# Embedding look-ups and feature crossing on one core: order of tile 1's transposes, look-ups and gathers, and how many fields tile 1 looks up

## The chip, the core and the metric

The kernel runs on one core of a Trainium2 chip. Its engines are TensorE (PE, with its weight loads as PEld), VectorE (DVE), ScalarE (ACT), GpSimd (POOL) and SyncE (SP); SP, ACT and POOL start transfers. The metric is the device time of one execution in microseconds, the median of several runs. The profile is of one execution.

## What is computed

A batch of 512 rows takes 26 embeddings of 32 numbers each, crosses them in two layers and puts the result through three dense layers.

```python
e = jnp.stack([tbl_0[ids[:, 0]], ..., tbl_25[ids[:, 25]]], axis=1)        # 512 x 26 x 32
x1 = jnp.einsum('bik,bjk,hij->bhk', e, e, W1) + b1[None, :, None]         # 128 features
x2 = jnp.einsum('bik,bjk,hij->bhk', x1, e, W2) + b2[None, :, None]
z = jnp.sum(jnp.concatenate([x1, x2], axis=1), axis=-1)                   # 512 x 256
h = jnp.concatenate([z, dense_ctx], axis=1)
h = jnp.maximum(h @ W_top1 + b_top1, 0.0)
h = jnp.maximum(h @ W_top2 + b_top2, 0.0)
y = h @ W_top3
```

Everything is float32.

## The kernel before

The batch is cut into four tiles of 128 rows. Each engine has its instruction stream written out by hand; semaphores alone order the engines among each other.

*Fields.* The 26 fields are reordered and cut into three parts (`PARTS`): part 0 has fields 0 to 15, part 1 has 16 to 22, part 2 has 23 to 25. A row of an embedding reaches `rows[t]` in one of two ways. Most are gathered by POOL with an indirect DMA, one instruction per field and tile, in the order of `GATHERS` (L102): tile by tile, part 0, 1, 2. From the second tile on, three semaphores (`s_got`) take turns, and a gather waits until the one three places before it has landed. The nine fields of `SMALL` have tables small enough to be held in SBUF (`small`), and a tile looks up the first `looked(t)` of them: DVE builds a one-hot matrix from the indices (`one_hot`, tile `idb`, sent by SP per tile), PE multiplies it with the table (`look_up`, L334), DVE masks and reduces the product (`pick`, L713 and L718). `PICKED = [7, 7, 3, 3]` says how many look-up products a tile has; with 7 all nine fields are looked up, with 3 five of them. The two PSUM banks 6 and 7 take products in turn, so a look-up waits for the masking (`s_pick`) two before it. SP sends the indices of tile 3 when `s_em` shows that the last look-up of tile 1 is done (L288).

*A tile's own work.* `turn(t, part)` (DVE, L734) transposes a part of `rows[t]` into `prod`. It waits until all gathers up to that part's last one in the order of `GATHERS` have landed. ACT's `spread` (L585) turns each part into block-diagonal operands `diag`, four instructions a part; `take_factor` (L594, L596) copies parts 0 and 1 to PSUM; DVE's `lows` (L889, L892) and `lasts` (L900, L903) multiply pairs of fields in `prod` (the row products). PE's `step(t, s)` (L396, L408), four a tile, multiplies `prod` with `diag`; ACT's `evict` and DVE's `take_bands` copy the results to `t0` and `t1`. Then follow `z2` and `z2_low` (L413, L421) with the prepared weights `v0` and `v1`, `z1` (L426, L428) with `z1w`, and the dense layers 1 to 3 (L439 to L459), with ACT's `z[1]`, `z[0]`, `relu1` and `relu2` in between. `step(t, 0)` waits for all three spreads of its tile.

*Preparation, once.* PE forms products of the weights (`SETUP`, kinds fold, ctB, ctA), ACT copies them to SBUF, DVE adds them into `fold_a` and `fold_b` (`add`, L788; two signals on `s_cross`), and PE transposes these (kinds v0 and v1, L368 and L371) for ACT to copy to `v0` and `v1`. This surrounds tile 0 and the start of tile 1, and is where the change lies. There PE's stream is: the four steps of tile 0, look-ups 0 and 1 of tile 1, the transposes of `fold_a`, ten products of Z2, look-ups 2 and 3, the 16 transposes of `fold_b`, look-ups 4 and 5, `z2_low`, look-up 6, the other 16 products of Z2, then `z1` and the dense layers of tile 0, then tile 1. DVE's stream is: tile 0's row products, the one-hot of tile 1, additions into `fold_a`, then into `fold_b`, the seven picks with `z1w` (L818) behind the fourth, `turn(1, 0)` behind the sixth, `turn(1, 1)`, and tile 1's row products. `z1w` is the sum of two halves of a weight matrix.

Of the kernel before, what the change touches and what calls it, by code (L numbers as in the profile page):

```python
# [9 lines left out]
ALU = mybir.AluOpType  # L10
# [4 lines left out]
FIELDS = 26  # L15
# [70 lines left out]
PICKED = [7, 7, 3, 3]  # L86
FIRST = [sum(PICKED[:t]) for t in range(TILES + 1)]
NEEDS = [[sum(SMALL[e0] < PARTS[part][1] for e0, _ in PICKS[:n]) for part in range(3)] for n in PICKED]
# [7 lines left out]
def gathered(t, part):  # L96

    return [f for f in range(*PARTS[part][0:2]) if f not in SMALL[:looked(t)]]
# [3 lines left out]
GATHERS = [(t, part, f) for t in range(TILES) for part in range(3) for f in gathered(t, part)]  # L102
# [41 lines left out]
def dlrm_tower(nc, io, tables, out):  # L144
    with ExitStack() as ctx:
# [169 lines left out]
        def _(pe):  # L315
# [152 lines left out]
            look_up(1, 0)  # L468
            look_up(1, 1)
# [9 lines left out]
            z2(0, NA)  # L479
            look_up(1, 2)  # L480
            look_up(1, 3)
            for q in range(DONE["v1"], len(SETUP)):
                make(q)
            look_up(1, 4)
            look_up(1, 5)
            pe.wait_ge(s_sf, DONE["v1"])
            z2_low(0, False)
            look_up(1, 6)
            pe.wait_ge(s_sf, len(SETUP))
            z2(NA, FIELDS, True)  # L490
# [27 lines left out]
        def _(act):  # L518
# [61 lines left out]
            def spread(t, part):  # L580

                f0, f1, col = PARTS[part]
                act.wait_ge(s_turn[part], t + 1)
                for r in range(QUADS):
                    ins = nc.scalar.activation(diag[:, :, r, f0:f1], prod[:, :, col:col + f1 - f0], ACT.Identity,  # L585
                                               scale=quad[:, r:r + 1])
                ins.then_inc(s_diag, 1)
# [38 lines left out]
            for q in range(HIGH, len(SETUP)):  # L626
                take(q)
            act.wait_ge(s_vec, 32)
            for t in range(TILES):
                more = t < TILES - 1  # L630
                if t:
                    evict(t)
                if more and t == 0:
                    take_factor(t + 1, 0)
                if more:
                    spread(t + 1, 0)
                if more and t:
                    take_factor(t + 1, 0)
                if more:
                    take_factor(t + 1, 1)  # L640
                if more and t:
                    spread(t + 1, 1)
                act.wait_ge(s_z2, t + 1)
                nc.scalar.activation(z[1][:], Z2[:, 0:P], ACT.Identity, bias=b2x32[:, 0:1]).then_inc(s_z2s, 1)
                act.wait_ge(s_z1, t + 1)
                nc.scalar.copy(z[0][:], Z1[:, 0:P]).then_inc(s_z1s, 1)
                if more and t == 0:
                    spread(t + 1, 1)
                relu1(t)
                if more:  # L650
                    spread(t + 1, 2)
                relu2(t)
# [3 lines left out]
        def _(dve):  # L656
# [65 lines left out]
            def turn(t, part):  # L722
# [8 lines left out]
                dve.wait_ge(s_sum, FIRST[t] + NEEDS[t][part])  # L731
# [77 lines left out]
            add(terms, 1, True)  # L809
            dve.wait_ge(s_sf, DONE["ctA"])  # L810
# [3 lines left out]
            for i in range(PICKED[1]):  # L814
                pick(1, i)
                if i == 3:
                    dve.wait_ge(s_w1t, 16)
                    nc.vector.tensor_tensor(z1w[:], w1t[:, 0, :, :], w1t[:, 1, :, :], ALU.add).then_inc(s_z1w, 1)  # L818
                if i == 5:
                    turn(1, 0)  # L820
            turn(1, 1)
            products(1)
            for t in range(1, TILES - 1):
                take_bands(t, 0)
                one_hot(t + 1)
                for s in range(1, STEPS):
                    take_bands(t, s)
                    for i in LOOKED[t][s]:
                        pick(t + 1, i)
                turn(t + 1, 0)  # L830
                turn(t + 1, 1)
# [156 lines left out]
```

## Time and profile before

| | |
|---|---|
| median of 3 runs | 152.92 us (152.73 to 154.37) |
| the profiled execution | 153.36 us |
| its span in the profile | 151.6 us |
| PE busy | 143.2 us (94%), 1208 instructions |
| DVE busy | 100.9 us (67%), 327 instructions |
| ACT busy | 80.0 us (53%), 220 instructions |
| POOL busy | 80.3 us (53%), 84 instructions |
| gathers | 76, 1045 ns each in the mean |

The span is what lies between the first and the last instruction; the time of the run holds 1.8 us more. Busy shares are means over the whole span. A chain of waits follows the end back to what released each step; a timeline lists an engine's instructions with the idle time before them; the table by stretches gives busy time and TensorE's granted clock (1.00 is 2.4 GHz, 0.50 is 1.2 GHz).

### The profile page before, as it was taken

What the parts mean: (1) busy time and instruction counts of PE and PEld (TensorE: products, weight loads), DVE (VectorE), ACT (ScalarE), POOL (GpSimd) and SP (SyncE); (2) the same over time, 40 slices, a digit from 0 to 9 for tenths busy, and PEclk for the clock granted to TensorE, in tenths of its full rate; (3) what the DMA queues carried; (4) which work ended last, traced back from release to release, by engine and by line L of the source; (5) the groups of instructions that cost most, each with busy time, mean ns of one, the idle gap of its engine ahead of it and who ended that gap; (6) DMA issues with size and microseconds to landing.
All of it is one profiled execution on the core that took longest, in us unless ns stands there. A gap on an engine that the chain in (4) does not pass through costs nothing.

```text
span 151.6 us, 3188 instructions
## 1 busy us (share of the span) xinstructions
PE 143.2 (94%) x1208; PEld 136.6 (90%) x1208; DVE 100.9 (67%) x327; ACT 80.0 (53%) x220; POOL 80.3 (53%) x84
## 2 busy tenths in 40 slices
PE   6969999999998499999999999999999999999994
PEld 6958899899997289999999999999999999999992
DVE  4445889799999969998547749956682995231000
ACT  0321459968859051994644395554429564660132
POOL 2577777776799877577777777777500000000000
PEclk9999999999999869999999999999999999999999
DMA  4999210127720011301101001100100000000000
GB/s 112 384 410 377 69 13 13 15 29 228 200 95 9 9 17 29 82 15 17 13 13 18 14 14 13 19 14 13 17 2 2 0 4 0 0 4 0 0 0 1
DMA packets 5186, 8.65 MB, mean 57 GB/s; under 512 B 1746, under 2 KB 3474, under 8 KB 5171
## 3 DMA queue, kind: packets, MB, share of 16 engines
q1 hardware_dynamic: 2130, 5.46, 11.0%
q0 software_dynamic: 2432, 1.25, 5.2%
q10 hardware_dynamic: 608, 1.74, 3.1%
q8 instruction: 9, 0.15, 0.4%
q14 instruction: 7, 0.05, 0.1%
HBM read 8.45 MB, written 0.00 MB: 56 GB/s over the span
## 4 chain that ended last, share of the span: by engine, by line
PE 70%; DVE 17%; DMA 8%; ACT 2%; issue 1%; SPq 1%; DVEq 0%
PE bank L396 15%; PE bank L413 14%; PE bank L408 9%; PE bank L334 8%; DMA small<-in_small_dram 6%; DVE fold_b L788 5%; PE bank L451 5%; DVE fold_a L788 4%; PE bank L421 3%; PE bank L351 3%; PE bank L441 3%; PE bank L439 3%; PE bank L444 2%; PE bank L368 2%; PE bank L428 2%; ACT diag L585 2%
## 5 line engine op out<-in xcount | busy, mean ns | idle before, releaser
L309 POOL DMA_INDIRECT rows<-in_tbl_dram,idx x76 | 79.4, 1045 | 28.0 <-issue 19.8
L396 PE MATMUL bank<-diag,prod 128*128 128x108 f32 x256 | 32.0, 278 | 0.4 <-DVE prod L903 0.4
L396 PEld LDWEIGHTS bank<-diag,prod 128*128 128x128 f32 x256 | 30.1, 192 | 1.6 <-issue 1.3
L558 ACT COPY t<-bank 128x432 f32<-128x432 f32 x32 | 15.0, 522 | 18.8 <-PE bank L396 18.4
L413 PE MATMUL bank<-t,v 128*128 128x128 f32 x208 | 24.1, 275 | 0.0
L413 PEld LDWEIGHTS bank<-t,v 128*128 128x128 f32 x208 | 23.9, 192 | 0.3
L585 ACT ACTIVATE diag<-prod,quad 128x512 f32<-128x512 f32 (+2 forms) x44 | 20.9, 562 | 5.3 <-DVE prod L734 5.3
L780 DVE COPY t<-bank 16x96 f32<-16x96 f32 (+1 forms) x48 | 11.4, 238 | 16.6 <-PE bank L408 16.1
L334 PE MATMUL bank<-small,idb 128*128 128x256 f32 (+1 forms) x56 | 17.1, 420 | 3.6 <-DVE w1p L713 2.8
L408 PE MATMUL bank<-diag,prod 128*80 128x44 f32 x256 | 20.4, 243 | 0.0
L408 PEld LDWEIGHTS bank<-diag,prod 128*80 128x80 f32 x256 | 20.0, 152 | 0.0
L889 DVE TENSOR_TENSOR prod<-bank,prod 128x256 f32<-128x256 f32 (+3 forms) x64 | 14.5, 296 | 5.5 <-ACT bank L594 5.5
L713 DVE TENSOR_TENSOR w1p<-bank,chosen 128x512 f32<-128x512 f32 (+2 forms) x20 | 11.2, 558 | 6.2 <-PE bank L334 5.3
L334 PEld LDWEIGHTS bank<-small,idb 128*128 128x128 f32 x56 | 9.7, 195 | 5.0 <-DVE w1p L713 3.4
L567 ACT COPY t<-bank 64x160 f32<-64x160 f32 (+1 forms) x48 | 12.0, 249 | 2.6 <-PE bank L408 2.3
L718 DVE TENSOR_REDUCE rows<-w1p 128x64 f32<-128x512 f32 (+2 forms) x20 | 11.1, 553 | 0.7
L900 DVE TENSOR_TENSOR prod<-bank,prod 128x200 f32<-128x200 f32 x32 | 11.3, 355 | 0.1
L892 DVE TENSOR_TENSOR prod<-bank,prod 128x1024 f32<-128x1024 f32 x8 | 9.7, 1215 | 0.0
L351 PEld LDWEIGHTS bank<-w1s,w2t 128*128 128x128 f32 x52 | 7.5, 191 | 1.8 <-issue 1.0
L351 PE MATMUL bank<-w1s,w2t 128*128 128x128 f32 (+1 forms) x52 | 8.2, 296 | 0.9 <-DMA w2t<-in_w2t_dram 0.9
L734 DVE STREAM_TRANSPOSE prod<-rows 128x512 f32<-128x512 f32 (+2 forms) x12 | 8.0, 697 | 1.2 <-DMA rows<-in_tbl_dram,idx 0.6
L451 PE MATMUL bank<-h,wt 128*128 128x128 f32 x64 | 8.0, 278 | 0.0
(75 smaller groups left out, 164.0 us busy)
## 6 DMA issues: line engine op xcount, KB each, us to landing
small<-in_small_dram SPq DMA_DIRECT2D x2, 640.0 KB, 10.6
rows<-in_tbl_dram,idx POOLq DMA_INDIRECT x76, 2.4
idb<-in_idt_dram SPq DMA_DIRECT2D x2, 576.0 KB, 9.9
w2t<-in_w2t_dram ACTq DMA_DIRECT2D x2, 512.0 KB, 8.8
wt<-in_W_top_dram SPq DMA_DIRECT2D x2, 512.0 KB, 3.7
w1p<-in_w1p_dram ACTq DMA_DIRECT2D x1, 640.0 KB, 4.8
w2t<-in_w2t_dram SPq DMA_DIRECT2D x1, 640.0 KB, 12.3
idb<-in_idt_dram SPq DMA_DIRECT2D x2, 320.0 KB, 3.9
```

Source lines behind the costliest of these rows:

```text
L309: pool.indirect_dma_start(rows[t][:, f, :], None, tables[f], bass.IndirectOffsetOnAxis(ap=idx[:, t, f:f + 1], axis=0)).then_inc(s_got[k % ...
L334: mm = nc.tensor.matmul(ps[:, c], onehot[:, t % 2, e * P:(e + 1) * P], small[:, SPLACE[e]:SPLACE[e + 1]], start=True, stop=True)
L351: mm = nc.tensor.matmul(ps[:, i * width:(i + 1) * width], w2t[:, x0 + i, :], w1s[:, 0:width], start=True, stop=True)
L396: mm = nc.tensor.matmul(m0[:, g % GBANK, :, 0:JW], prod[:, G, 0:P], diag[:, G, :, :], start=True, stop=True)
L408: mm = nc.tensor.matmul(m1[:, g], prod[:, G, P:P + M1], diag[:, G, :, A0:], start=True, stop=True)
L413: mm = nc.tensor.matmul(Z2[:, 0:P], v0[:, J2[j], :], t0[:, J2[j], :], start=j == 0, stop=end and j == j1 - 1)
L451: mm = nc.tensor.matmul(L2[m][:, 0:P], wt2[:, c, chunk(m)], h1[:, c, :], start=c == 0, stop=c == MT1 - 1)
L558: ins = nc.scalar.copy(t0[:, :, n:n + NBANK], src)
L567: return nc.scalar.copy(dst, src)
L585: ins = nc.scalar.activation(diag[:, :, r, f0:f1], prod[:, :, col:col + f1 - f0], ACT.Identity, scale=quad[:, r:r + 1])
L788: ins = nc.vector.tensor_tensor(dest, dest, term[second], ALU.add)
L889: eng.tensor_tensor(prod[:, g, PB[d]:PB[d + 1]].rearrange("p g (c i) -> p g c i", c=2), with_dims(factor[:, g, 0:], (A0, groups), (NB, 2), ...
```

## The change

Tile 1 has five look-up products and not seven, so fields 16 and 17 of tile 1 are gathered: 78 gathers in all, 19 in tile 1. In tiles 1 to 3, part 1 is gathered first, then part 0, then part 2. `NEEDS` counts, for a part, only the picks up to the last that fills a field of this part.

On PE, look-ups 0 and 1 of tile 1 stand behind the first ten products of Z2, then come `z2_low`, the transposes of `fold_b`, look-ups 2 and 3, and the last 16 products of Z2 in fours, each four behind ACT's copy of its weights, with look-up 4 behind the second four. On DVE, `turn(1, 1)` stands between the additions into `fold_a` and those into `fold_b`; `turn(1, 0)` and then `z1w` stand behind all five picks. In tiles 2 and 3 `turn(t, 1)` is made behind the second `take_bands` of the tile before. On ACT, `spread(t, 1)` comes ahead of the factor copies (for tile 1 ahead of the copies of the `fold_b` transposes), part 1's factor ahead of part 0's, and `spread(t, 0)` is cut in two halves, around the copies of z[1] and z[0].

```diff
-PICKED = [7, 7, 3, 3]
+PICKED = [7, 5, 3, 3]
-NEEDS = [[sum(SMALL[e0] < PARTS[part][1] for e0, _ in PICKS[:n]) for part in range(3)] for n in PICKED]
+NEEDS = [[max((i + 1 for i in range(n) if SMALL[PICKS[i][0]] in range(*PARTS[part][0:2])), default=0)
+          for part in range(3)] for n in PICKED]
...
-GATHERS = [(t, part, f) for t in range(TILES) for part in range(3) for f in gathered(t, part)]
+GATHERS = [(t, part, f) for t in range(TILES) for part in ((1, 0, 2) if t else (0, 1, 2)) for f in gathered(t, part)]
...
                 step(0, s)
-            look_up(1, 0)
-            look_up(1, 1)
             pe.wait_ge(s_e0, STEPS - 1)
...
             z2(0, NA)
+            look_up(1, 0)
+            look_up(1, 1)
+            pe.wait_ge(s_sf, DONE["v1"])
+            z2_low(0, False)
+            for q in range(DONE["v1"], len(SETUP)):
+                make(q)
             look_up(1, 2)
             look_up(1, 3)
             for q in range(DONE["v1"], len(SETUP)):
-                make(q)
-            look_up(1, 4)
-            look_up(1, 5)
-            pe.wait_ge(s_sf, DONE["v1"])
-            z2_low(0, False)
-            look_up(1, 6)
-            pe.wait_ge(s_sf, len(SETUP))
-            z2(NA, FIELDS, True)
+                pe.wait_ge(s_sf, q + 1)
+                j0 = NA + SETUP[q][1]
+                z2(j0, j0 + 4, q == len(SETUP) - 1)
+                if q == DONE["v1"] + 1:
+                    look_up(1, 4)
...
+            for q in range(HIGH, DONE["v1"]):
+                take(q)
+            spread(1, 1)
+            for q in range(DONE["v1"], len(SETUP)):
                 take(q)
             act.wait_ge(s_vec, 32)
             for t in range(TILES):
                 more = t < TILES - 1
                 if t:
                     evict(t)
-                if more and t == 0:
-                    take_factor(t + 1, 0)
-                if more:
-                    spread(t + 1, 0)
                 if more and t:
-                    take_factor(t + 1, 0)
+                    spread(t + 1, 1)
                 if more:
                     take_factor(t + 1, 1)
-                if more and t:
-                    spread(t + 1, 1)
+                    take_factor(t + 1, 0)
+                    spread(t + 1, 0, 0, QUADS // 2)
                 act.wait_ge(s_z2, t + 1)
                 nc.scalar.activation(z[1][:], Z2[:, 0:P], ACT.Identity, bias=b2x32[:, 0:1]).then_inc(s_z2s, 1)
                 act.wait_ge(s_z1, t + 1)
                 nc.scalar.copy(z[0][:], Z1[:, 0:P]).then_inc(s_z1s, 1)
-                if more and t == 0:
-                    spread(t + 1, 1)
+                if more:
+                    spread(t + 1, 0, QUADS // 2, QUADS)
...
             add(terms, 1, True)
+            turn(1, 1)
             dve.wait_ge(s_sf, DONE["ctA"])
             terms = low_terms(fold_b, ct_a, ct_b)
             add(terms, 0, False)
             add(terms, 1, True)
             for i in range(PICKED[1]):
                 pick(1, i)
-                if i == 3:
-                    dve.wait_ge(s_w1t, 16)
-                    nc.vector.tensor_tensor(z1w[:], w1t[:, 0, :, :], w1t[:, 1, :, :], ALU.add).then_inc(s_z1w, 1)
-                if i == 5:
-                    turn(1, 0)
-            turn(1, 1)
+            turn(1, 0)
+            dve.wait_ge(s_w1t, 16)
+            nc.vector.tensor_tensor(z1w[:], w1t[:, 0, :, :], w1t[:, 1, :, :], ALU.add).then_inc(s_z1w, 1)
             products(1)
...
                     take_bands(t, s)
+                    if s == 1:
+                        turn(t + 1, 1)
                     for i in LOOKED[t][s]:
                         pick(t + 1, i)
                 turn(t + 1, 0)
-                turn(t + 1, 1)
                 products(t + 1)
```

The stream of PE from the last products of tile 0's steps to tile 0's Z1, before (L334 is a look-up, L368 and L371 the transposes of the folds, L413 the products of Z2, L421 `z2_low`, L426 the first of Z1):

```order
L334 MATMUL bank<-small,idb 128x256 x4
L368 MATMUL bank<-ident,fold_a 128x128 x10
L371 MATMUL bank<-ident,fold_a 64x128 x10
L413 MATMUL bank<-t,v 128x128 x10
L334 MATMUL bank<-small,idb 128x256
L334 MATMUL bank<-small,idb 128x320
L368 MATMUL bank<-ident,fold_b 128x128 x16
L334 MATMUL bank<-small,idb 128x320 x2
L421 MATMUL bank<-t,v 128x128 x5
L334 MATMUL bank<-small,idb 128x320
L413 MATMUL bank<-t,v 128x128 x16
L426 MATMUL bank<-t,z1w 128x128
```

and of the change (its lines are one higher):

```order
L369 MATMUL bank<-ident,fold_a 128x128 x10
L372 MATMUL bank<-ident,fold_a 64x128 x10
L414 MATMUL bank<-t,v 128x128 x10
L335 MATMUL bank<-small,idb 128x256 x4
L422 MATMUL bank<-t,v 128x128 x5
L369 MATMUL bank<-ident,fold_b 128x128 x16
L335 MATMUL bank<-small,idb 128x256
L335 MATMUL bank<-small,idb 128x320
L414 MATMUL bank<-t,v 128x128 x8
L335 MATMUL bank<-small,idb 128x320
L414 MATMUL bank<-t,v 128x128 x8
L427 MATMUL bank<-t,z1w 128x128
```

The look-ups and `z2_low` moved in the stream, the transposes of `fold_b` stand ahead of look-ups 2 and 3, and two look-ups are gone.

The stream of DVE behind the additions into `fold_b`, from the fourth pick of tile 1 to its first row products, before (L713 and L718 are a pick, L818 is `z1w`, L734 a transpose of 16, 7 or 3 fields):

```order
L713 TENSOR_TENSOR w1p<-bank,chosen 128x320
L718 TENSOR_REDUCE rows<-w1p 128x32
L818 TENSOR_TENSOR z1w<-w1t 128x512
L713 TENSOR_TENSOR w1p<-bank,chosen 128x320
L718 TENSOR_REDUCE rows<-w1p 128x32
L713 TENSOR_TENSOR w1p<-bank,chosen 128x320
L718 TENSOR_REDUCE rows<-w1p 128x32
L734 STREAM_TRANSPOSE prod<-rows 128x16x32
L713 TENSOR_TENSOR w1p<-bank,chosen 128x320
L718 TENSOR_REDUCE rows<-w1p 128x32
L734 STREAM_TRANSPOSE prod<-rows 128x7x32
L889 TENSOR_TENSOR prod<-bank,prod 128x16x16
```

and of the change (L715 and L720 are a pick, L737 a transpose, L822 `z1w`):

```order
L715 TENSOR_TENSOR w1p<-bank,chosen 128x320
L720 TENSOR_REDUCE rows<-w1p 128x32
L715 TENSOR_TENSOR w1p<-bank,chosen 128x320
L720 TENSOR_REDUCE rows<-w1p 128x32
L737 STREAM_TRANSPOSE prod<-rows 128x16x32
L822 TENSOR_TENSOR z1w<-w1t 128x512
L891 TENSOR_TENSOR prod<-bank,prod 128x16x16
```

The two last picks are gone, `z1w` stands behind the transpose of part 0 and not between picks, and the transpose of part 1 (7 fields) is no longer here: it stands ahead of the additions into `fold_b`.

The stream of ACT from `v1`'s last copies to tile 0's relus, before (L540 copies the `fold_b` transposes, L594 and L596 are the factor copies, L585 the spreads, L644 and L646 z[1] and z[0], L602 the relus):

```order
L540 COPY v<-bank 128x512 x4
L594 COPY bank<-prod 128x512
L585 ACTIVATE diag<-prod,quad 128x32x16 x4
L594 COPY bank<-prod 128x32x7
L596 COPY prod<-prod 128x32x4
L644 ACTIVATE z<-bank,b2x 128x128
L646 COPY z<-bank 128x128
L585 ACTIVATE diag<-prod,quad 128x32x7 x4
L602 ACTIVATE h<-bank,vec 128x128 x4
L585 ACTIVATE diag<-prod,quad 128x32x3 x4
```

and of the change (L587 are the spreads):

```order
L587 ACTIVATE diag<-prod,quad 128x32x7 x4
L542 COPY v<-bank 128x512 x4
L597 COPY bank<-prod 128x32x7
L599 COPY prod<-prod 128x32x4
L597 COPY bank<-prod 128x512
L587 ACTIVATE diag<-prod,quad 128x32x16 x2
L646 ACTIVATE z<-bank,b2x 128x128
L648 COPY z<-bank 128x128
L587 ACTIVATE diag<-prod,quad 128x32x16 x2
L605 ACTIVATE h<-bank,vec 128x128 x4
L587 ACTIVATE diag<-prod,quad 128x32x3 x4
```

The spread of part 1 went ahead of the copies of the transposes, the factor copies ahead of the spread of part 0, and this spread now lies around z[1] and z[0].

## Rows read from the trace of the kernel before

**Rows 1.** Chain of waits, in order of time: start us, us, what.

```profile
42.70 3.94 DVE fold_b L788 x18
...
50.00 0.61 DVE w1p L713
...
53.61 2.78 PE bank L368 x16
...
59.12 3.57 PE bank L413 x32
62.69 0.22 PE bank L426 x2
...
68.49 1.90 PE bank L396 x16
```

**Rows 2.** Timeline of PE, 42 to 54 us: start, us, what [idle before <-releaser].

```profile
42.29 1.97 PE L334 MATMUL bank<-small,idb 128*128 128x256 f32 x8
44.10 1.25 PE L368 MATMUL bank<-ident,fold_a 128*128 128x128 f32 x10
45.20 1.04 PE L371 MATMUL bank<-ident,fold_a 128*64 128x128 f32 x8
...
50.66 0.70 PE L334 MATMUL bank<-small,idb 128*128 128x256 f32 x2 [1.98 <-DVE w1p L713]
52.17 1.43 PE L334 MATMUL bank<-small,idb 128*128 128x320 f32 x2 [0.82 <-DVE w1p L713]
```

**Rows 3.** Table by stretches: us, busy us of PE, PEld, DVE, ACT, POOL, PEclk, DMA share, GB/s.

```profile
48.70:52.10 3.40, 0.70 (x2) 0.30 (x2) 3.26 (x10) 0.40 (x2) 3.07 (x2) 1.00 0.03 5
52.20:55.50 3.30, 3.30 (x12) 2.80 (x13) 3.02 (x6) 0.73 (x2) 2.51 (x3) 0.50 0.10 15
```

**Rows 4.** Timeline of DVE, 37 to 62 us.

```profile
37.14 5.56 DVE L788 TENSOR_TENSOR fold_a<-fold_a,ct_b 128x160 f32<-128x160 f32 x17
...
54.86 0.74 DVE L818 TENSOR_TENSOR z1w<-w1t 128x512 f32<-128x512 f32 x1
...
59.01 1.15 DVE L734 STREAM_TRANSPOSE prod<-rows 128x512 f32<-128x512 f32 x1
...
61.13 0.60 DVE L734 STREAM_TRANSPOSE prod<-rows 128x224 f32<-128x224 f32 x1
```

**Rows 5.** Timeline of POOL, the 24th to the 33rd gather.

```profile
39.59 1.08 POOL L309 DMA_INDIRECT rows<-in_tbl_dram,idx  x1 [0.30 <-issue]
40.97 4.07 POOL L309 DMA_INDIRECT rows<-in_tbl_dram,idx  x1 [0.30 <-issue]
...
47.77 3.07 POOL L309 DMA_INDIRECT rows<-in_tbl_dram,idx  x1 [0.30 <-issue]
51.14 0.94 POOL L309 DMA_INDIRECT rows<-in_tbl_dram,idx  x1 [0.30 <-issue]
...
57.38 0.94 POOL L309 DMA_INDIRECT rows<-in_tbl_dram,idx  x1 [0.30 <-issue]
```

**Rows 6.** Tile view of rows: landing of the gather that started at 39.59.

```profile
DMA to landing us min/median/max: 3.9/3.9/3.9
```

**Rows 7.** The same of the gather that started at 57.38.

```profile
DMA to landing us min/median/max: 2.7/2.7/2.7
```

**Rows 8.** Timeline of SP's queue, 58 to 61 us.

```profile
59.15 0.33 SPq L289 DMA_DIRECT2D idb<-in_idt_dram  x1
```

**Rows 9.** Tile view of idb: landing of that transfer.

```profile
DMA to landing us min/median/max: 3.4/3.4/3.4
```

**Rows 10.** Tile view of rows: landing of the two gathers started from 58.5 to 60.

```profile
DMA to landing us min/median/max: 3.0/3.6/4.1
```

**Rows 11.** Timeline of ACT, at 67 us.

```profile
67.03 1.25 ACT L585 ACTIVATE diag<-prod,quad 128x96 f32<-128x96 f32 x4
```

**Rows 12.** Timeline of POOL, the 54th gather.

```profile
84.23 0.95 POOL L309 DMA_INDIRECT rows<-in_tbl_dram,idx  x1 [0.30 <-issue]
```

**Rows 13.** Timeline of DVE, at 89 us.

```profile
89.23 1.82 DVE L889 TENSOR_TENSOR prod<-bank,prod 128x256 f32<-128x256 f32 x8 [2.74 <-ACT bank L594]
```

More of the change, by code:

```diff
@@ L578, in put_bands, with spread @@
                 ins.then_inc(s_eg, 1)
-            def spread(t, part):
+            def spread(t, part, r0=0, r1=QUADS):
                 f0, f1, col = PARTS[part]
                 act.wait_ge(s_turn[part], t + 1)
-                for r in range(QUADS):
+                for r in range(r0, r1):
                     ins = nc.scalar.activation(diag[:, :, r, f0:f1], prod[:, :, col:col + f1 - f0], ACT.Identity,
                                                scale=quad[:, r:r + 1])
-                ins.then_inc(s_diag, 1)
+                if r1 == QUADS:
+                    ins.then_inc(s_diag, 1)
             def take_factor(t, part):
@@ L625, in _ @@
             put_bands(STEPS - 1)
-            for q in range(HIGH, len(SETUP)):
+            for q in range(HIGH, DONE["v1"]):
+                take(q)
+            spread(1, 1)
+            for q in range(DONE["v1"], len(SETUP)):
                 take(q)
@@ L730, in turn @@
                         dve.wait_ge(s_got[k % WINDOW], 16 * in_ring(k))
-                dve.wait_ge(s_sum, FIRST[t] + NEEDS[t][part])
+                if NEEDS[t][part]:
+                    dve.wait_ge(s_sum, FIRST[t] + NEEDS[t][part])
                 if t and part == 0:
```

## The prediction

> **What bounds the kernel now.** I read the chain of waits first. From 68.49 us, where tile 1's first products start, it stays on TensorE (PE) until the last tile's final layer, so whatever moves that start moves the end by as much, unless a later tile begins to wait. Ahead of it the chain runs through VectorE (DVE): the additions into `fold_b` from 42.70 to 50.00, the first look-up product, then PE again, with tile 1's Z1 at 62.69 and the step at 68.49 [rows 1]. The PE timeline shows what was lost in between: PE sat 1.98 us before a look-up of 0.70 us and 0.82 us before the next, from 48.68 to 52.17 [rows 2]. Then the table by stretches: with 0.70 us of work in 48.7 to 52.1 PE was granted half its clock (0.50, so 1.2 of 2.4 GHz) in 52.2 to 55.5 [rows 3]. There one look-up of 320 columns took 1.43 us, and 16 transposes took 2.78 us [rows 1, 2] where ten take 1.1 at full clock (from 44.10 to the next group's 45.20, so 0.11 each and 1.8 for 16). Four look-up products of 256 columns take 1.81 at full clock (42.29 to 44.10), 0.45 each, so one of 320 columns about 0.55. Hence some 0.9 + 1.0 = 1.9 us went to the clock.
>
> **The start of tile 1, step by step.**
> *DVE.* `turn(1, 1)` now stands between the additions into `fold_a` (37.14 + 5.56 = 42.70) and those into `fold_b` [rows 4]. It needs the seven gathers of part 1. They are the 18th to the 24th now, since two fields more are gathered and part 1 goes first. The 24th started at 39.59 [rows 5] and landed 3.9 us later [rows 6], so at 43.5: DVE waits 0.8 us, transposes for 0.60 [rows 4], and starts `fold_b` at 44.1 instead of 42.70. These additions take 7.3 us, so they end at 51.4, 1.4 later. Queued behind the waiting transpose are all the look-up products and, through `s_cross`, PE's 16 transposes of `fold_b`. The shorter one-hot of tile 1 only lengthens the wait for the gathers: nothing is counted.
>
> *PE.* The two look-ups that stood ahead of the `fold_a` transposes go behind `z2(0, NA)`. What took 44.10 to 48.68 starts at 42.7 and ends by 47.3; look-ups 0 and 1 (1.8) end at 49.1, `z2_low` (ten records at 3.57/32 = 0.11 each [rows 1]) at 50.2. So 2.9 us of work lie where PE idled. PE then waits until 51.4 for `fold_b`, 1.2 us. With the clock kept, the 16 transposes end at 53.2, look-ups 2 and 3 (0.45 + 0.55) at 54.2, eight products of Z2 (16 x 0.11 = 1.8) at 56.0, look-up 4 at 56.5, the last eight at 58.3. Look-ups 5 and 6 are gone, and their four DVE instructions too. PE could begin Z1 4.4 us earlier than before (62.69).
>
> *What it waits for instead.* Z1 needs `z1w`, which DVE now makes after `turn(1, 0)`, and this needs all of part 0, whose last gather is the 33rd and not the 26th. Before, the 33rd started at 57.38 and landed 2.7 us later, at 60.1 [rows 5, 7]. Two things act on it. First, gathers hardly proceed while DVE adds into the folds: the one at 40.97 took 4.07 us and the one at 47.77 took 3.07, against 0.94 [rows 5], and the latter ended at 50.84, 0.84 after the additions did. During DVE's new wait of 0.8 us the 25th is let through (ending near 43.5), the 26th follows by 44.8, and one or two more get through in `fold_b` plus one at its end (51.4 + 0.84 = 52.2). So the 28th or the 29th ends at 52.2. With 1.25 us per gather ((57.38 - 51.14)/5) the 33rd starts at 57.5 or 56.3, and by itself would land at 60.2 or 59.0.
> Second, SP sends tile 3's indices when tile 1's last look-up is done: at 59.15, landing after 3.4, at 62.55 [rows 8, 9]. The two gathers after the 33rd, started at 57.38 + 1.25 = 58.6 and at 59.9 and caught by it, landed after 4.1 and 3.0, at 62.7 and 62.9 [rows 10], 0.2 to 0.3 behind the indices. Now the last look-up is done at 56.5, so the indices land at 60.0 and the 33rd gather, whichever start it has, at about 60.2. I take 60.2; bounds 59.0 and 61.0.
> The Trainium skill ("SBUF — State Buffer", section "SBUF: two separate sides") has a DVE instruction with two SBUF inputs lock out a GpSimd one that reads SBUF, for its whole duration; the slow gathers agree. By that rule alone, with the transfer of the indices no hindrance, the early start would give the first rival below.
>
> *From there.* `turn(1, 0)` (1.1, in the row of 59.01 [rows 4]) ends at 61.3, `z1w` (0.74 [rows 4]) at 62.0, Z1 starts at 62.05: 0.6 earlier than before. ScalarE (ACT) is beside this: factor and half a spread after 61.3 (0.6 + 1.3), so z[1] is there at 63.5, and PE, with Z1 and three context products ahead, needs it at about 63.7. Spreading part 2 took 1.25 [rows 11], behind the four relus, and would end 0.1 to 0.2 us ahead of the step as it did before: no cost, but no room for more gain either.
>
> *The clock.* PE has nothing from 58.3 to 62.05, 3.7 us. In the trace, 2.8 us of idling around 0.70 of work was followed by 3.3 us at half clock [rows 2, 3]. If the same follows here it falls on Z1, layer 1 and layer 2, 5.8 us of unbroken work (62.69 to 68.49), and costs at most 3.3/2 = 1.65 us; part may still lie in the idle time, so I take 1.5, bounds 0 and 1.7.
> The Trainium skill ("TensorE: Matmul & The Clock Gate", Part 1) says that the default state is the throttled one and that activity releases it: it speaks against this change, which closes one gap and opens a longer one.
>
> **Sum.** -0.6 (Z1 starts earlier) + 1.5 (half clock behind the new gap) = +0.9, which I round to +0.8, since about 0.1 of the clock's share may hide under the spread of part 2. The profiled execution took 153.36 us (span 151.6), so 154.2 by it; its median of three is 152.92, so **153.7 us**.
>
> **Later tiles.** Two more gathers put tile 2's last of part 0 at the 54th place, which started at 84.23 before [rows 12]: landing some 2.4 us later, by 86.6, so `turn(2, 0)` ends near 87.7 instead of 86.0. But its row products waited 2.74 us for ACT and started at 89.23 [rows 13], because a whole spread of part 0 stood ahead of the factor copy. Now the copies come first: products at 88.3 to 88.8. Nothing is late for PE; tile 3 has more room. The cover gone would cost up to 1 us a tile. Removing `s_sum` waits for parts without look-ups and moving tiles 2 and 3's part 1 forward costs nothing: DVE idles there.
>
> **Rivals.**
> 1. *The gather lands early.* The 33rd starts at 56.3 and lands at 59.0: turn 60.1, `z1w` 60.85, Z1 at 60.9, gap 2.6 us. For it: the wait of DVE frees POOL; against: both gathers that met the indices in flight were late. Without a clock loss -1.8: 151.1 us. Chance 0.2.
> 2. *Landing at 60.2, clock kept.* For: the trace's fall came after two gaps with work between, and one gap may be read otherwise; against: this gap is longer than those two together (2.8). -0.6: 152.3 us. Chance 0.2.
> 3. *It does all that it says.* Everything of part 0 is there at 58: Z1 at 58.3, -4.4: 148.5 us. Needs the gather 2 us earlier than any row allows. Chance 0.04.
> 4. *Slower: the clock falls at the first gap too.* PE waits 1.2 us before the `fold_b` transposes, more if part 1 lands late. If half clock is granted from 51.4 on, these and the look-ups take 1.65 more, look-up 4 ends at 58.2, the indices go out then and land at 61.6, the 33rd gather at 61.8, Z1 starts at 63.7, and the later gap costs its 1.5: +1.0 + 1.5 = +2.5, 155.4 us. It decides once part 1 lands some 0.8 us later than 43.5, for then this gap is as long as the 1.98 us of the trace. Against: PE is busy without a break in the 8 us ahead. Chance 0.1.
>
> **How the numbers follow.** The forecast holds 0.46, with a range of its own from 153.2 to 154.3. About 1% (1.5 us) is what a measurement of this kernel can tell from no change. Faster by more than that: rivals 1 and 3: 0.25 in round numbers. Slower: rival 4 and the forecast's tail: 0.15. Within 1%: 0.6. From 151.0 to 154.9 leaves out rivals 3 and 4 and a sliver of 1: 0.8 inside.
>
> **What would show it.** Right: DVE waits near 43 us for a gather; a PE gap of 3 to 4 us ends with `z1w` at about 62; the granted clock is 0.50 for some 3 us from about 62; none near 52 to 55; no PE gap afterwards. Wrong: the 33rd gather lands before 59.5; or Z1 follows Z2 at once; or the clock stays at 1.00 behind the gap; or PE waits in tile 2 or 3, for z[1] or a row product.

## The result and the profile after

| | before | changed |
|---|---|---|
| median | 152.94 us (151.43 to 154.37, 10 runs) | 149.20 us (148.85 to 155.42, 10 runs) |
| ratio, 95% interval | | 0.979 (0.975 to 0.983) |
| profiled execution, its span | 153.36, 151.6 us | 149.68, 147.9 us |
| mean granted clock in that profile | 0.989 | 1.00 |
| gathers, mean of one | 76, 1045 ns | 78, 1006 ns |

The change makes the kernel 2.1% faster. The ratios, here and below, compare only those runs of each kernel that lie within 1.5% of its fastest one, so a ratio need not be that of the two medians. The prediction of 153.7 us (151.0 to 154.9) was wrong, and wrong in direction.

The chain of waits of the changed kernel, start and length in us, from the end of the additions into `fold_a` to tile 1's first step, against [rows 1]:

```profile
40.06 2.52 DVE fold_a L791 x7
42.59 0.53 DVE prod L737
43.12 3.78 DVE fold_b L791 x18
...
48.00 2.28 DVE fold_b L791 x11
50.28 0.14 issue
50.42 1.94 PE bank L369 x16
52.36 0.97 PE bank L335 x4
53.33 1.78 PE bank L414 x16
55.12 0.54 PE bank L335 x2
55.66 1.78 PE bank L414 x16
57.44 1.37 issue
58.81 0.46 PE bank L427 x2
...
64.84 1.90 PE bank L397 x16
```

`turn(1, 1)` (L737) follows the additions at once, and `fold_b` ends at 50.28, 0.3 us later than before. The 16 transposes take 1.94 us where they took 2.78. Z2 ends at 57.44, Z1 starts at 58.81 (62.69 before), the first step at 64.84 (68.49 before): 3.65 us earlier, and the span is shorter by 151.6 - 147.9 = 3.7. Behind the step PE has one short wait in either kernel, 0.23 us near the end.

The timeline of DVE says what Z1 waited for (the bracket is the idle time before an instruction and its releaser), against [rows 4]:

```profile
42.49 0.62 DVE L737 STREAM_TRANSPOSE prod<-rows 128x224 f32<-128x224 f32 x1
...
55.69 0.49 DVE L715 TENSOR_TENSOR w1p<-bank,chosen 128x320 f32<-128x320 f32 x1 [0.48 <-PE bank L335]
56.22 0.49 DVE L720 TENSOR_REDUCE rows<-w1p 128x32 f32<-128x320 f32 x1
56.94 1.14 DVE L737 STREAM_TRANSPOSE prod<-rows 128x512 f32<-128x512 f32 x1 [0.23 <-DVE rows L720]
57.93 0.67 DVE L822 TENSOR_TENSOR z1w<-w1t 128x512 f32<-128x512 f32 x1
```

Neither transpose waited for a gather: the first did not wait, the second waited 0.23 us for DVE's own last pick. `z1w`, made behind it, ends at 58.6, and PE, idle for 1.37 us, starts Z1 at 58.81.

The table by stretches, for the time from the last products of tile 0's steps to tile 0's Z1 (columns as in [rows 3]), first of the kernel before:

```profile
42.30:62.70 20.40, 17.61 (x121) 15.79 (x120) 18.22 (x56) 9.69 (x26) 16.41 (x12) 0.92 0.15 33
```

and of the changed kernel, with the stretches of [rows 3]:

```profile
42.40:58.80 16.40, 14.66 (x115) 13.66 (x114) 15.03 (x49) 10.01 (x29) 13.13 (x10) 1.00 0.15 34
```
```profile
48.70:52.10 3.40, 3.16 (x28) 2.98 (x27) 3.26 (x11) 1.76 (x6) 3.10 (x2) 1.00 0.02 5
52.20:55.50 3.30, 3.30 (x25) 2.93 (x24) 2.70 (x6) 0.94 (x2) 2.39 (x4) 1.00 0.07 10
```

The stretch is 4.0 us shorter. PE's busy time fell by 2.95 us: 1.1 us are the two look-ups of 0.54, and the other 1.9 us are put down to the half clock of 52.2 to 55.5 (the first experiment shows 1.7 us of it). Its idle time fell from 2.79 to 1.74. So in this pair of profiles 1.1 us are work left out, 1.7 to 1.9 us are the clock and 1.05 us are idle time. Z1 starts 3.88 us earlier and the step 3.65, so 0.2 us were given back between them. The clock is not the same in every run, though, and the medians have to be read with it. These are the runs by the mean granted clock of each:

| kernel | 0.999 to 1.00 | 0.988, 0.989 | 0.977, 0.978 | 0.967 |
|---|---|---|---|---|
| before (28 runs, timed beside the first four experiments) | 151.3 (11) | 152.9 (11) | 154.1 (6) | |
| changed (12 runs) | 149.1 (7) | 150.3 (4) | | 155.4 (1) |

Each cell is the median in us and the number of runs. At the full clock (0.999 or 1.00) the change is worth 2.2 us; the other 1.5 of the 3.7 between the medians come from its being at the full clock in most runs, where the kernel before is so in 11 of 28.

### The profile page after: what moved, and what is told of

It is laid out like the page before. It is cut to its first block, busy times and chain, and to the rows that moved or that the text cites. A ratio compares the mean times of both kernels' runs of the same rounds, so it can differ in the third digit from the quotient of the medians.

```text
span 147.9 us, 3169 instructions
## 1 busy us (share of the span) xinstructions
PE 141.7 (96%) x1204; PEld 136.1 (92%) x1204; DVE 99.3 (67%) x323; ACT 80.5 (54%) x220; POOL 79.4 (54%) x86
## 3 DMA queue, kind: packets, MB, share of 16 engines
q10 hardware_dynamic: 608, 1.74, 3.2%
## 4 chain that ended last, share of the span: by engine, by line
PE 70%; DVE 16%; DMA 8%; ACT 2%; issue 2%; SPq 1%; DVEq 0%
PE bank L397 15%; PE bank L414 14%; PE bank L409 9%; PE bank L335 7%; DMA small<-in_small_dram 7%; PE bank L452 5%; DVE fold_b L791 5%; DVE fold_a L791 4%; PE bank L352 3%; PE bank L442 3%; PE bank L440 3%; PE bank L445 2%; PE bank L422 2%; PE bank L429 2%; ACT diag L587 2%
## 5 line engine op out<-in xcount | busy, mean ns | idle before, releaser
L310 POOL DMA_INDIRECT rows<-in_tbl_dram,idx x78 | 78.5, 1006 | 29.2 <-issue 20.7
L587 ACT ACTIVATE diag<-prod,quad 128x512 f32<-128x512 f32 (+2 forms) x44 | 21.3, 563 | 0.2 <-DVE prod L737 0.2
L335 PE MATMUL bank<-small,idb 128*128 128x256 f32 (+1 forms) x52 | 14.8, 401 | 0.5 <-DMA small<-in_small_dram 0.5
L715 DVE TENSOR_TENSOR w1p<-bank,chosen 128x512 f32<-128x512 f32 (+2 forms) x18 | 10.2, 565 | 5.1 <-PE bank L335 4.3
L720 DVE TENSOR_REDUCE rows<-w1p 128x64 f32<-128x512 f32 (+2 forms) x18 | 10.1, 560 | 0.6
L335 PEld LDWEIGHTS bank<-small,idb 128*128 128x128 f32 x52 | 8.9, 191 | 1.2 <-issue 0.6
L319 PE MATMUL bank<-ident 128*128 128x128 f32 x44 | 8.0, 369 | 1.4 <-POOL ident L299 1.4
L737 DVE STREAM_TRANSPOSE prod<-rows 128x512 f32<-128x512 f32 (+2 forms) x12 | 8.4, 699 | 1.5 <-DMA rows<-in_tbl_dram,idx 0.7
L319 PEld LDWEIGHTS bank<-ident 128*128 128x128 f32 x44 | 7.8, 281 | 1.4 <-POOL ident L299 1.4
```

The lines of the kernel that those rows point to most:

```text
L310: pool.indirect_dma_start(rows[t][:, f, :], None, tables[f], bass.IndirectOffsetOnAxis(ap=idx[:, t, f:f + 1], axis=0)).then_inc(s_got[k % ...
L319: nc.tensor.matmul(bank[7][:, 0:P], ident[:], ident[:], start=True, stop=True)
L335: mm = nc.tensor.matmul(ps[:, c], onehot[:, t % 2, e * P:(e + 1) * P], small[:, SPLACE[e]:SPLACE[e + 1]], start=True, stop=True)
```

## Where the count of the gathers went wrong

The timeline of POOL was read from 10 us on, and the first gather in it, at 9.34, was taken for the first of all. The same view of the kernel before from 0 us:

```profile
5.30 1.15 POOL L309 DMA_INDIRECT rows<-in_tbl_dram,idx  x1 [3.75 <-DMA idx<-in_ids_dram]
6.75 0.94 POOL L309 DMA_INDIRECT rows<-in_tbl_dram,idx  x1 [0.30 <-issue]
8.00 1.03 POOL L309 DMA_INDIRECT rows<-in_tbl_dram,idx  x1 [0.30 <-issue]
9.34 1.25 POOL L309 DMA_INDIRECT rows<-in_tbl_dram,idx  x1 [0.31 <-issue]
```

Three gathers lie ahead. So [rows 5] show the 27th to the 36th gather and not the 24th to the 33rd, as their heading says, and [rows 12] the 57th. In the changed kernel the 24th and the 33rd are these:

```profile
34.72 0.94 POOL L310 DMA_INDIRECT rows<-in_tbl_dram,idx  x1 [0.30 <-issue]
...
51.41 0.94 POOL L310 DMA_INDIRECT rows<-in_tbl_dram,idx  x1 [0.30 <-issue]
```

The trace has no landing for the 33rd. The gather at 53.90 took 2.2 us to land, so the 33rd was there near 53.7 by estimate, 3 us ahead of its transpose at 56.94.

## Experiments

All were timed beside the kernel before. Full clock means a mean granted clock of 0.999 or 1.00.

### PE kept busy in the gap of the kernel before

```diff
             z2(0, NA)
+            pe.wait_ge(s_e1, STEPS)
+            pe.wait_ge(s_eg, STEPS)
+            for _ in range(8):
+                nc.tensor.matmul(bank[5][:, 0:P], ident[:], ident[:], start=True, stop=True)
             look_up(1, 2)
```

> The kernel before, with eight extra 128x128 products (result unused) on PE between the first ten products of Z2 and look-up 2, where PE sat 1.98 us waiting for DVE. They take 1.8 us and should end just before PE is released. Theory C (PE's clock was half of full for 3.3 us behind that gap and this lay on the path, 1.9 us of the gain): the granted clock stays 1.00 in 52 to 55.5 us, the look-up and the 16 transposes take 0.55 and 1.8 us again, and the time falls by 1.6 to 1.9 us, to about 151.1. Rival S (the clock's fall cost nothing, since DVE's picks and the transposes paced tile 1 and PE would only have waited longer): 152.9, with a new PE gap before look-up 4 or 6.

Measured: 151.31 us (151.08 to 151.52, 11 runs), ratio 0.994 (0.990 to 0.998). All eleven runs were at the full clock. PE's timeline and its stretch:

```profile
47.97 1.95 PE L483 MATMUL bank<-ident 128*128 128x128 f32 x16
49.96 0.70 PE L334 MATMUL bank<-small,idb 128*128 128x256 f32 x2
51.48 0.81 PE L334 MATMUL bank<-small,idb 128*128 128x320 f32 x2 [0.82 <-DVE w1p L717]
52.12 1.91 PE L368 MATMUL bank<-ident,fold_b 128*128 128x128 f32 x16
53.87 1.24 PE L334 MATMUL bank<-small,idb 128*128 128x320 f32 x4
```
```profile
52.20:55.50 3.30, 3.30 (x26) 2.98 (x25) 3.04 (x7) 2.05 (x4) 2.39 (x4) 1.00 0.08 12
```

In the kernel before, the look-up of 52.17 [rows 2] and the 16 transposes were followed by the next look-ups at 56.22:

```profile
56.22 1.24 PE L334 MATMUL bank<-small,idb 128*128 128x320 f32 x4
```

That is 4.05 us there, and 2.39 us here (51.48 to 53.87): 1.7 us for the clock. Useless products in an idle place removed the half clock from every run, where 17 of 28 runs of the kernel before have it. The time is that of the kernel before in its full-clock runs (151.3), 1.4 us under its median and 1.6 us under its runs at 0.989. Theory C holds: the clock's fall there lay on the path.

### Five look-ups alone

```diff
-PICKED = [7, 7, 3, 3]
+PICKED = [7, 5, 3, 3]
...
             look_up(1, 4)
-            look_up(1, 5)
...
-            look_up(1, 6)
...
             for i in range(PICKED[1]):
                 pick(1, i)
...
-                if i == 5:
-                    turn(1, 0)
+            turn(1, 0)
             turn(1, 1)
```

> The kernel before with five look-up products in tile 1 instead of seven (fields 16 and 17 of tile 1 gathered), all orders as before; turn(1, 0) behind the fifth pick. Theory C: PE loses two look-ups of 0.54 us that stood behind the clock's fall on an unbroken PE stretch, so Z1 and the end come 1.1 us earlier: about 151.8; the gap and the half clock stay. Rival S (DVE's picks and ACT's spreads set tile 1's start, PE's look-ups did not): the two picks less save about 2 us on DVE, which nothing waits for; 152.9, or slower if two more gathers are waited for.

Measured: 151.02 us (6 runs), ratio 0.988 (0.981 to 0.995). At the full clock 150.26 (3 runs) against 151.3, at 0.989 151.85 (3) against 152.9: 1.0 to 1.1 us at either clock, as Theory C has it for two look-ups on PE. The median of six lies lower, as half of these runs were at the full clock. The rest of the gain at the full clock, 150.3 to 149.1, is that of the new orders together.

### PE's new order alone

The kernel before, with the rows of PE in the change, and look-ups 4, 5 and 6 behind the second, third and fourth four products of Z2:

```diff
-            look_up(1, 0)
-            look_up(1, 1)
             pe.wait_ge(s_e0, STEPS - 1)
...
+                z2(j0, j0 + 4, q == len(SETUP) - 1)
+                if q >= DONE["v1"] + 1:
+                    look_up(1, q - DONE["v1"] + 3)
```

> The kernel before with the changed order of PE's stream alone (look-ups 0 and 1 behind the first products of Z2, then z2_low, then the transposes of fold_b; Z2's last 16 products in fours with look-ups 4, 5 and 6 behind the second, third and fourth); seven look-ups, DVE, ACT and POOL as before. Theory C: no PE gap over 0.5 us before the transposes, no half clock; PE is done with Z2 near 57.5. What then holds is ACT: z[1] comes behind the pick of look-up 6, turn(1, 0), a factor copy and a whole spread, about 63 us, against 63.8 before: -0.8 to -1.5 us, 151.4 to 152.1. Rival P (PE's order holds the whole gain beside the two look-ups): -2.6 us, 150.3.

Measured: 154.32 us (152.93 to 155.14, 12 runs), ratio 1.012 (1.008 to 1.017): slower than before. The mechanism was the expected one, its price was not. ACT and PE:

```profile
59.37 0.59 ACT L595 COPY bank<-prod 128x512 f32<-128x512 f32 x1 [6.14 <-DVE prod L735]
59.90 2.61 ACT L586 ACTIVATE diag<-prod,quad 128x512 f32<-128x512 f32 x4
...
62.89 0.36 ACT L645 ACTIVATE z<-bank,b2x 128x128 f32<-128x128 f32 x1
```
```profile
63.30 0.79 PE L439 MATMUL bank<-dctx,wt1c 16*128 16x128 f32 x2 [2.94 <-ACT z L645]
```
```profile
62.50:69.00 6.50, 5.70 (x25) 5.47 (x26) 6.33 (x24) 4.72 (x17) 4.74 (x6) 0.51 0.07 14
```

PE reached the last context product 2.94 us before ACT had z[1], which stood behind a whole spread. Then the clock was at half for over 6 us of tile 0's dense layers. No run was at the full clock, and nine of twelve were at 0.978. At the same clock the kernel is hardly slower than the one before (153.0 against 152.9 us at 0.989, 154.5 against 154.1 at 0.978), so what this order lost it lost mainly through the clock. Alone it does not pay; no run has it with ACT's new order alone, or with fewer picks alone.

### Tile 1's part 1 transposed and spread late

```diff
             add(terms, 1, True)
-            turn(1, 1)
             dve.wait_ge(s_sf, DONE["ctA"])
...
+            turn(1, 1)
             turn(1, 0)
...
-            spread(1, 1)
...
-                if more and t:
+                if more:
                     spread(t + 1, 1)
```

> The changed kernel with turn(1, 1) moved back behind tile 1's picks (ahead of turn(1, 0)) and tile 1's spread of part 1 behind the copies of the transposes, ahead of part 1's factor copy. Theory C: z1w comes 0.5 us later, and ACT, which had 0.2 us to spare at the start of tile 1's first step, carries 1.66 us of spreading more behind turn: +1.0 to +1.6 us over the changed kernel, 150.2 to 150.8. Rival S (the early transpose and spread are cover only and PE's order and the two look-ups hold all): 149.2.

Measured: 152.42 us (151.02 to 156.53, 14 runs), ratio 0.997 (0.992 to 1.002): no faster than the kernel before, and 3.2 us slower than the changed one. Five runs were at 0.989 with 151.3, where the changed kernel has 150.3; none was at the full clock. The profiled one is among the longest (155.45 us, mean granted clock 0.967):

```profile
40.05 6.50 POOL L310 DMA_INDIRECT rows<-in_tbl_dram,idx  x1 [0.30 <-issue]
...
54.01 0.94 POOL L310 DMA_INDIRECT rows<-in_tbl_dram,idx  x1 [0.30 <-issue]
```
```profile
54.55 0.33 SPq L290 DMA_DIRECT2D idb<-in_idt_dram  x1
```
```profile
55.49 0.59 DVE L734 STREAM_TRANSPOSE prod<-rows 128x224 f32<-128x224 f32 x1
58.18 1.14 DVE L734 STREAM_TRANSPOSE prod<-rows 128x512 f32<-128x512 f32 x1 [2.09 <-DMA rows<-in_tbl_dram,idx]
```
```profile
60.05 0.77 PE L427 MATMUL bank<-t,z1w 128*128 128x128 f32 x2 [3.74 <-issue]
```

One gather took 6.50 us while DVE added into the folds without a break. The 33rd, part 0's last, so started at 54.01 and not at 51.41; tile 3's indices left 0.54 us behind it, and it took 4.0 us to land. DVE waited 2.09 us for it, and PE's gap grew to 3.74 us, with the granted clock at 0.50 from 60.05 to 69.9 us. At equal clock the loss against the changed kernel is the 1.0 us of Theory C; both theories missed the late gather and the clock. It is the chain that the prediction had forecast for the change itself. The slowest run of the changed kernel has the same time and clock (155.42 us, 0.967); whether a slow gather lay behind it too is not shown, as no trace of it is kept.

### A break in DVE's additions

The kernel of the last section, with one more transpose on DVE, of a constant table into a tile that nothing reads:

```diff
             add(terms, 1, True)
+            nc.vector.transpose(spare[:], small[:, 0:7 * EMB])
             dve.wait_ge(s_sf, DONE["ctA"])
```

> The kernel with turn(1, 1) moved back behind the picks (e4), with an extra DVE transpose of 224 columns of a constant table into a tile that nothing reads, in the place that turn(1, 1) had between the two sets of additions. Theory G (an additional part of the early transpose's worth is that DVE, between two long rows of additions with two SBUF inputs, does something with one input and lets a gather through): gathers near 40 us no longer take 6.5 us, DVE does not wait for a gather before turn(1, 0), and the time falls by 0.5 to 1 us against e4, to about 151.3 to 151.8. Rival H (the slow gather there is chance, or the place of the transpose does not matter to it): the time of e4 plus 0 to 0.5 us, 152.4 to 152.9, with the same spread.

Measured: 151.45 us (149.75 to 154.66, 6 runs), ratio 0.990 (0.980 to 0.999). The profile shows the gathers let through and no wait of DVE for one:

```profile
40.15 0.94 POOL L311 DMA_INDIRECT rows<-in_tbl_dram,idx  x1 [0.30 <-issue]
41.62 1.11 POOL L311 DMA_INDIRECT rows<-in_tbl_dram,idx  x1 [0.52 <-DMA rows<-in_tbl_dram,idx]
```

The median is 1.0 us under that without the break, as Theory G has it. But at 0.989 both have 151.3 to 151.4, and the gather at 40.15 got through before the break at 41.81. That part is inconclusive: how slow a gather is there also differs between kernels with the same code up to it (in the changed kernel's profile the one at 40.82 took 0.94 us; with edits far behind it, 2.56 at 41.06).

### Three gathers more: the world of the prediction

Three gathers into a tile that nothing reads, ahead of tile 1's, so that tile 1's stand where the wrong count had put them:

```diff
             for k, (t, part, f) in enumerate(GATHERS):
+                if (t, part, f) == GATHERS[17]:
+                    for i in range(3):
+                        pool.indirect_dma_start(
+                            spare[:, i, :], None, tables[f],
+                            bass.IndirectOffsetOnAxis(ap=idx[:, t, f:f + 1], axis=0)).then_inc(s_spare, 16)
```

> The changed kernel with three more gathers (into a tile that nothing reads) ahead of tile 1's, so that the gathers of tile 1 stand where the prediction had put them by its wrong count. Theory M (only the count was wrong, the chain built on it holds): DVE waits near 43 us for part 1's last gather, part 0's last one lands near 60 us together with tile 3's indices, Z1 starts near 62, PE idles over 3 us before it and is granted half its clock behind: 153 to 154.5 us. Rival N (the chain itself was wrong; three gathers later are still hidden, since 3 us lay between the landing of part 0's last gather, 53.7, and its transpose, 56.9): 149.2 to 150.2.

Measured: 153.77 us (150.44 to 157.65, 13 runs), 1.0 us above the median of the kernel before beside it (152.80); the ratio of 0.997 (0.990 to 1.004) holds only four of the 13. The timelines of DVE and PE in the profiled run, one of the longer ones (156.70 us, clock 0.967):

```profile
42.99 0.61 DVE L744 STREAM_TRANSPOSE prod<-rows 128x224 f32<-128x224 f32 x1 [1.21 <-DMA rows<-in_tbl_dram,idx]
59.73 1.14 DVE L744 STREAM_TRANSPOSE prod<-rows 128x512 f32<-128x512 f32 x1 [2.56 <-DMA rows<-in_tbl_dram,idx]
```
```profile
61.61 0.77 PE L434 MATMUL bank<-t,z1w 128*128 128x128 f32 x2 [3.70 <-issue]
```

DVE waits near 43 us and again until 59.7, PE idles 3.70 us (3.7 forecast), Z1 starts at 61.61 (62.05 forecast). The last gather of part 0 started at 55.62 and landed 3.9 us later, at 59.5, 0.2 behind the indices, which left at 56.15 and took 3.2. So in this run the chain up to Z1 is the forecast one, and only its count was false. The clock's term does not hold. The stretch behind the gap:

```profile
61.60:71.00 9.40, 9.39 (x41) 8.95 (x42) 9.23 (x36) 5.56 (x14) 7.22 (x8) 0.50 0.08 14
```

From Z1 to the step it took 10.4 us (61.61 to 71.99, where layer 2 ends) against 5.8: 4.6 us, not 1.5. Over the runs the loss varied: 150.9 at the full clock (3 runs), 153.2 at 0.989 (4), 155.9 to 157.7 below (6). The gap need not be 3.7 us in all of them: the next kernel took 150.87 us at the full clock with a gap of 2.10, so by estimate the three full-clock runs here had one near 2 us as well. That the median meets the predicted time is a coincidence of these.

### The same, with the indices sent later

```diff
-                sp.wait_ge(s_em, FIRST[t - 1])
+                sp.wait_ge(s_em, FIRST[t - 1] + (t == 3))
```

> The kernel with three more gathers, and tile 3's indices sent one look-up later (after tile 2's first look-up, near 75 us), so that their transfer meets none of tile 1's gathers. Theory M: part 0's last gather lands up to 1.2 us earlier than in the kernel with three more gathers alone: 0 to 1.2 us faster than that one, and still slower than the changed kernel. Rival N: the same time as the kernel with three more gathers.

Measured: 151.89 us (150.47 to 154.52, 6 runs), ratio 0.988 (0.978 to 0.997). In the profiled run (150.87 us, full clock) the gather that started at 55.61 landed after 2.3 us instead of 3.9, the transpose started at 58.11 instead of 59.73, and PE's gap shrank to 2.10:

```profile
59.98 0.46 PE L434 MATMUL bank<-t,z1w 128*128 128x128 f32 x2 [2.10 <-issue]
```

Between these two profiles, the gather in flight with the indices' transfer is 1.6 us late; the late turn's profile has 4.0 us for the same meeting. The medians are less clear. At the full clock the two kernels are close (150.7 and 150.9, three runs each), so most of the 1.9 us between the medians is again the clock, and with three of six runs at the full clock against three of 13 that may be chance in part.

### Z1's gap in the changed kernel: filled, or closed

Filled with six useless products between Z2 and Z1:

```diff
+            pe.wait_ge(s_e1, STEPS)
             pe.wait_ge(s_eg, STEPS)
+            for _ in range(6):
+                nc.tensor.matmul(bank[5][:, 0:P], ident[:], ident[:], start=True, stop=True)
             pe.wait_ge(s_pad, 1)
```

> The changed kernel with six extra 128x128 products (result unused, 1.3 us) on PE between Z2 and Z1, in its gap of 1.37 us. Theory C (the runs of the changed kernel above 150 us are those in which PE was granted half its clock for a stretch behind this gap): no run shows a granted clock below 0.999, all lie within 0.5 us of 149.2. Rival D (the clock falls at another place, or for another reason than this gap): about a third of the runs still at a granted clock of 0.989 and 150.3 us.

Measured: 149.12 us (148.86 to 152.35, 6 runs), ratio 0.979 (0.973 to 0.985). Five of six runs at the full clock, 148.9 to 149.9; one at 0.989 with 152.35, where the clock fell at a place that is not known. Theory C as it was put (no fallen clock at all) is not met, and one run of six does not tell it from Rival D's third. Whether this gap is where the changed kernel's clock falls stays open; none of its runs with a fallen clock has a trace.

`z1w` made behind the fourth pick:

```diff
                 pick(1, i)
+                if i == 3:
+                    dve.wait_ge(s_w1t, 16)
+                    nc.vector.tensor_tensor(z1w[:], w1t[:, 0, :, :], w1t[:, 1, :, :], ALU.add).then_inc(s_z1w, 1)
             turn(1, 0)
-            dve.wait_ge(s_w1t, 16)
-            nc.vector.tensor_tensor(z1w[:], w1t[:, 0, :, :], w1t[:, 1, :, :], ALU.add).then_inc(s_z1w, 1)
```

> The changed kernel with z1w made behind the fourth pick instead of behind turn(1, 0); ACT's order as it is. Theory C: Z1 follows Z2 at once near 57.5 us, but the last context product of layer 1 waits for z[1], which ACT makes behind turn(1, 0), the factor copies and half a spread, near 60 us: PE idles about 0.9 us there instead of 1.37 us before Z1, and the end comes 0.3 to 0.6 us earlier: 148.5 to 148.8 at the full clock. Rival Z (z1w is all of it, z[1]'s place is of no account): the 148.0 us of the kernel with both edits. Rival A (z[1]'s place is all of it): 149.1.

Measured: 150.33 us (148.81 to 151.32, 6 runs), ratio 0.986 (0.979 to 0.992): in the median 1.1 us slower than the changed kernel, whose ratio has 0.975 to 0.983. The profiled run is at 0.988:

```profile
57.55 0.39 PE L427 MATMUL bank<-t,z1w 128*128 128x128 f32 x2
57.77 0.83 PE L429 MATMUL bank<-t,z1w 112*128 112x128 f32 x6
58.53 0.93 PE L440 MATMUL bank<-dctx,wt1c 16*128 16x128 f32 x6
60.66 0.71 PE L440 MATMUL bank<-dctx,wt1c 16*128 16x128 f32 x2 [1.20 <-ACT z L646]
```
```profile
61.00:64.00 3.00, 3.00 (x14) 2.78 (x14) 2.83 (x10) 1.19 (x3) 2.34 (x3) 0.50 0.11 16
```

Z1 follows Z2 at once and PE then waits 1.20 us for z[1], as Theory C has it, and the one full-clock run has its 148.81. The other five fell to 0.989 or 0.988, which no theory had. In the profile the half clock stands right behind this gap of 1.20 us, which comes behind four products of Z1 and three of the context (16 rows each). One run of six at the full clock, against seven of 12 of the changed kernel, may also be chance.

With z[1] early as well:

```diff
+                if t == 0:
+                    act.wait_ge(s_z2, t + 1)
+                    nc.scalar.activation(z[1][:], Z2[:, 0:P], ACT.Identity, bias=b2x32[:, 0:1]).then_inc(s_z2s, 1)
+                if more:
                     take_factor(t + 1, 0)
...
```

For the other tiles z[1] stays where it was, and `z1w` is made behind the fourth pick as above.

> The changed kernel with z1w made behind the fourth pick, where DVE idles for 0.48 us, and in tile 0 ACT's copy of z[1] ahead of part 0's factor copy, where ACT idles for 1.21 us. Theory C (behind the look-ups, Z1 waits for z1w alone, 1.37 us of PE idling): Z1 follows Z2 at once, 57.5 instead of 58.8; ACT's spreads behind turn(1, 0) then set the first step, about 0.9 us earlier than 64.84: 148.3 at the full clock, and fewer runs with half clock. Rival A (ACT's spreads already set the step, Z1's start is free to move): 149.1.

Measured: 148.02 us (147.78 to 148.96, 6 runs), ratio 0.971 (0.966 to 0.976), all at the full clock: 1.2 us under the changed kernel, and 1.1 under its full-clock runs (149.1).

```profile
62.05 2.05 PE L452 MATMUL bank<-h,wt 128*128 128x128 f32 x16 [0.35 <-ACT h L605]
```

PE's last short wait there is for ACT's relu, behind the second half of the spread.

## Why the prediction was wrong, point by point

- *What bounds the kernel; the price of the half clock in the trace.* Right in kind: filling the gap gave 151.3 us in the median, and the full clock in every run. The price of 1.9 us was a little large: the same look-up and transposes took 1.7 us less at the full clock (2.39 against 4.05). And it was read as a constant of the kernel before. The profile on which the sum rests was a run at 0.989; the kernel's runs lie at three clocks, from 151.3 to 154.1.
- *"They are the 18th to the 24th now... The 24th started at 39.59".* This step failed. The places 18 to 24 are right, the start is that of the 27th. The true 24th started near 34.7 and had landed long before 42.5. With it fell DVE's wait of 0.8, the 1.4 us on `fold_b` (0.3 measured) and PE's gap of 1.2 us (0.24).
- *"Before, the 33rd started at 57.38".* The same error, and it decided the sign: that was the 36th. Landing near 54 and not at 60.2, the 33rd held up nothing. The kernel with three gathers more shows what the counted place would have meant: in its profiled run Z1 started at 61.6, with 1.6 us of it from the meeting with the indices. At the full clock that kernel takes 150.9 us, 0.4 under the 151.3 of the kernel before, where the forecast without the clock was -0.6.
- *PE's work (58.3 for the end of Z2).* 57.44 measured, 0.9 us earlier: `fold_b` came 1.1 us earlier (50.28, not 51.4), and the work behind it took 7.2 us where 6.9 were forecast.
- *Z1 waits for `z1w`, not for Z2.* Right in kind: the gap is there, 1.37 us and not 3.7, set by the last pick, `turn(1, 0)` and `z1w`.
- *The clock behind the gap, +1.5.* The gap was 1.37 us, and in the profiled run no half clock followed; seven of 12 runs are at the full clock. With three gathers more the clock fell in ten of 13 runs, and behind the gap of 3.7 us in the profiled one it cost 4.6 us. So where the long gap does come, the term had the right sign and was too small, its bound of 1.7 too; in the changed kernel it mostly did not come.
- *Later tiles.* Right: no wait of PE. Tile 2's products start 0.66 us after DVE is ready for them, where it was 2.74 [rows 13].
- *Rivals.* The third, "it does all that it says", at -4.4 us and 0.04, was nearest: -3.65 between the profiles. Its stated obstacle, a gather 2 us too late, was the miscount. The lower bound of the range leaned on the same count (a landing at 59.0 at the earliest), so the range could not hold the result.

On the two rules cited: the Trainium skill ("SBUF — State Buffer", section "SBUF: two separate sides") fits gathers of 2.1 to 6.5 us under DVE's additions against 0.94, but not every gather there is slow: in the changed kernel the one at 40.82 took 0.94 us in their midst. For the clock, the Trainium skill ("TensorE: Matmul & The Clock Gate", Part 1) has activity release the throttle; in the kernel with three gathers more PE was busy for 9.39 of 9.40 us and stayed at 0.50 through all of it. There the measurement decides: once fallen, the clock can stay down through unbroken work.

## What to carry to other kernels

Count queue entries from the first instruction of the trace, and check the count against a known event (a wait that the code ties to one entry), above all where one start time decides the sign. Take the granted clock of every run before costing a gap on TensorE: two medians can differ by how often the clock fell. A few useless products in an idle place test cheaply whether a gap is to blame. When one engine's stream is reordered, move its partners' results with it: PE's order alone lost 1.2%, mainly through the clock; `z1w` alone moved PE's gap from before Z1 to z[1], gained 0.3 us in its one full-clock run and nothing in the median; and `z1w` with z[1] gained 1.2 us against the changed kernel.

## What the runs showed of the hardware that was not expected

The same program, the kernel before, runs at mean granted clocks of 1.00, 0.989 and 0.978, in 151.3, 152.9 and 154.1 us. Behind two gaps of 3.7 us (three gathers more; the late turn) half clock lasted over 9 us with PE busy throughout. The length of the gap alone does not say whether the clock falls: behind one of 1.20 us it stood at 0.50 (`z1w` early), and behind one of 2.10 us PE's work up to the step ran at 1.00 (indices sent later). And an indirect gather that lands in 2.3 us alone took 3.9 when a transfer of 320 KB to all partitions left 0.5 us after its start.
